# ScalarE writes the normalised rows of later norms, with a new order of 801 steps and new engine tables

### What is the reference?

```python
# layer 0: masked cross-attention, then a norm with gain and bias
out = attn @ Wo.T + bo
x = out + residual
mu = jnp.mean(x, axis=-1, keepdims=True)
var = jnp.mean((x - mu) ** 2, axis=-1, keepdims=True)
x = (x - mu) / jnp.sqrt(var + 1e-05) * ln_g + ln_b
# layer 1
h = _ln(x, ln1_g, ln1_b)
...                                  # q, k, v from h; rope on q and k; causal softmax
x = x + (a @ sa_wo + sa_bo)
h = _ln(x, ln2_g, ln2_b)
...                                  # q from h, k and v from the context; softmax
x = x + (a @ ca_wo + ca_bo)
h = _ln(x, ln3_g, ln3_b)
return x + (jax.nn.gelu(h @ fc1_w + fc1_b) @ fc2_w + fc2_b)
```

### What was edited?

The 12 "hat" steps go from VectorE to ScalarE, which computes `res * rstd + offset` with one scale and one offset for each row. GpSimd computes the offset, `-mean * rstd`, in two more operations after the power and before it signals. ScalarE's "keep" and TensorE's "pv" have one more wait each. GpSimd does 15 of the 32 weight multiplications in place of 26, VectorE 17 in place of 6. The number of causal cuts on each engine and the number of items turned by VectorE stay; which ones they are changes. TAKES is new throughout; its 801 letters are cut here.

```diff
 WEIGHS = (
-    ("pool", "dve", "pool", "dve", "dve", "pool", "pool", "dve"),
-    ("pool", "pool", "pool", "dve", "pool", "pool", "pool", "dve"),
-    ("pool", "pool", "pool", "pool", "pool", "pool", "pool", "pool"),
-    ("pool", "pool", "pool", "pool", "pool", "pool", "pool", "pool"),
+    ("pool", "dve", "pool", "dve", "dve", "dve", "pool", "dve"),
+    ("dve", "pool", "pool", "dve", "pool", "dve", "dve", "dve"),
+    ("dve", "pool", "dve", "pool", "dve", "dve", "pool", "dve"),
+    ("dve", "pool", "dve", "pool", "pool", "pool", "pool", "pool"),
 )
-TURNED_BY_DVE = (0, 2, 4)
+TURNED_BY_DVE = (0, 4, 10)
 CUTS = (
-    "pool", "pe", "pe", "pool", "pool", "pool", "pool", "pe",
-    "pool", "pool", "pool", "pool", "pool", "pool", "pool", "pe",
+    "pe", "pe", "pool", "pool", "pool", "pool", "pool", "pool",
+    "pool", "pe", "pool", "pool", "pool", "pool", "pool", "pe",
 )
 TAKES = (
-    "pppppppppvMpMMppppMMMMMMMMMMMppppvpMMAMMMMMAMAMMAAAMAMAApAMAAAMpMMMpMAvpAMAAAMcMAMMpccAApAMAcAAccAAc"
+    "ppppppppppvppppMpMMMMMMMvMMMMMMMMMpMMpppMMMMAMAMAMApAMAAAAMAAAAMMMAAMMppAMAMAApcMccAApMccMcAAAMAAvpA"
...
@@
+        offset = several(B, "offset", [P, T])
@@
-            def inverse_deviation(b, n):
+            def inverse_deviation(b, n, with_offset):
                 pool.wait_ge(var_ready[b], n)
-                pool.tensor_tensor(rstd[b][:], var[b][:], minus_half[:], ALU.pow).then_inc(rstd_ready[b], 1)
+                power = pool.tensor_tensor(rstd[b][:], var[b][:], minus_half[:], ALU.pow)
+                if with_offset:
+                    settle(power)
+                    settle(pool.tensor_tensor(offset[b][:], mv[b][:, :, 0], rstd[b][:], ALU.mult))
+                    power = pool.tensor_scalar(offset[b][:], offset[b][:], -1.0, None, ALU.mult)
+                power.then_inc(rstd_ready[b], 1)
@@ stats, on GpSimd
-                    inverse_deviation(b, a + 1 + k if a == LAYER0 else a + 2)
+                    inverse_deviation(b, a + 1 + k if a == LAYER0 else a + 2, a != LAYER0 or k == 1)
@@ on ScalarE
                 if kind == "keep":
+                    if k == 0 and n >= RING and (n - RING) // B == CROSS:
+                        act.wait_ge(v_full, V_AT[PLACE[("fc2", n - RING, 0)]] + 1)
...
+                if kind == "hat":
+                    act.wait_ge(rstd_ready[b], a + 2)
+                    for t in range(T):
+                        ins = act.activation(hat[n % RING][:, t, :], res[b][:, t, :], ACT.Identity,
+                                             bias=offset[b][:, t:t + 1], scale=rstd[b][:, t:t + 1])
+                    ins.then_inc(hat_ready, 1)
@@ on VectorE
-                if kind == "hat":
-                    normalised(n, a + 2).then_inc(hat_ready, 1)
@@ on TensorE
                 if kind == "pv":
                     bank, i, kt = STEPS[a][k]
                     place = pv_at(n, k)
+                    if k == 0:
+                        pe.wait_ge(v_out, V_AT[PLACE[("v", n, 0)]] + 1)
```

More of the change, by code:

```diff
@@ L195 @@
 TAKES = (
-    "pppppppppvMpMMppppMMMMMMMMMMMppppvpMMAMMMMMAMAMMAAAMAMAApAMAAAMpMMMpMAvpAMAAAMcMAMMpccAApAMAcAAccAAc"
[L197 to L203, removed]
+    "ppppppppppvppppMpMMMMMMMvMMMMMMMMMpMMpppMMMMAMAMAMApAMAAAAMAAAAMMMAAMMppAMAMAApcMccAApMccMcAAAMAAvpA"
+    "cAMMcApAAMvAMpMpcMMAAccpMMccpkApMMAcAAMMAMAMMAcAAcMMpMMMAAMMMMpAAMMMppMMMAMMAAMMMAcMcpMcMkAAMMMMMMcM"
+    "AMAAMMMMMvAAcpMAMAAccMMMMMMMAcMAMMMMpAMMMcMMMAcpMAMMAMMAMAMpMAMAAAAMAAcMAMMAAMAMMcAMAcAAMAvpAMMMAMMA"
+    "MMcAMAAMApAApMAMAMAMcMAAAAMAAMAcMAMAAAAMAAAAkAApAAcAAcAAAAAAMMMpAApMAMAMMAMAMMAMpMMMAMAMAMMAMMMAMAMM"
+    "AAcMAAMMAvAMMAAAAMAcMMAMAApMMAMAMAMMpAMAMMAAAMAMMcAAMAAAApAvcAAkcAAAAMAMAAApMAMMAAMAMMAMAMAAMMMAAMMA"
+    "MAApMAMMMAMAMMAMpApMAAMMAAMMMAAMAAcAMAMAMAMpAMMAMMAMMMMcAAMMcAMMMAAMAMAApAvAMAAcMAAMpAMAApAAcpAAcAAM"
+    "AAAAApAAAAcAAAMAcpMAAAMAAMAAAMApMAMAAAMAAAAAAAAAAMpAAMAMcpMAMcAAcMApMAMAApAMcMpAAAAvcMAApAMMvMAMMcpA"
+    "cAcMMpAAAMMcMMpMMAAAcpApAAAfAMvfAAAMMcAMMcMAMAMAAcMAMMAAMMcAAAAcAAMMfAAcAAAAAAAfAccAAAAAAcAcccfccfcf"
     "f"
```

### Where does the old version spend its time?

How to read it: one execution, slowest core, us unless ns; L and a number is a source line. 1 busy time by engine, 2 the same in 40 slices (tenths; PEclk the granted TensorE clock), 3 DMA queues, 4 the chain that set the end, 5 groups by cost and what they waited for, 6 DMA issues and landing times.

```text
span 471.0 us, 7795 instructions
## 1 busy us (share of the span) xinstructions
PE 373.8 (79%) x2864; PEld 196.6 (42%) x2864; DVE 311.9 (66%) x682; ACT 271.4 (58%) x379; POOL 222.4 (47%) x252
## 2 busy tenths in 40 slices
PE   3167987585579387999779996999889868899886
PEld 1044453242234144444344453545533534545354
DVE  3176879769979997978627971897741749181540
ACT  6863643156134421676745666566787868677642
POOL 8232677339549952556444644362654646010110
PEclk9577998689579867999979999999999999999999
DMA  6367330013103030030042003120121223100001
GB/s 194 111 182 246 90 109 13 0 49 123 34 6 100 1 98 2 6 102 1 15 125 68 1 1 106 33 77 9 40 66 21 64 59 100 26 19 6 22 1 45
DMA packets 36737, 27.96 MB, mean 59 GB/s; under 512 B 12495, under 2 KB 35727, under 8 KB 36444
## 3 DMA queue, kind: packets, MB, share of 16 engines
q1 hardware_dynamic: 36700, 27.47, 19.4%
HBM read 5.53 MB, written 1.05 MB: 14 GB/s over the span
## 4 chain that ended last, share of the span: by engine, by line
PE 41%; DVE 23%; ACT 14%; POOL 6%; DMA 6%; SPq 5%; issue 5%; ACTq 0%; DVEq 0%; POOLq 0%
PE ps_o L901 10%; DVE hat L668 8%; PE ps_v L842 7%; DVE negm L727 7%; PE ps_e L868 5%; ACT e L608 5%; SPq L428 4%; DMA q_flat<-m_tr 3%; PE ps_v L934 3%; PE ps_e L796 2%; DMA k_flat<-k 2%; PE ps_e L926 2%; PE ps_v L848 2%; PE ps_e L877 2%; PE ps_v L915 2%
## 5 line engine op out<-in xcount | busy, mean ns | idle before, releaser
L608 ACT ACTIVATE e<-ps_e 77x1024 f32<-77x1024 f32 (+2 forms) x192 | 148.9, 807 | 95.9 <-PE ps_e L868 41.0
L727 DVE TENSOR_REDUCE negm<-ps_v 128x6 f32<-128x462 f32 (+5 forms) x272 | 153.4, 614 | 61.3 <-PE ps_v L842 35.0
L901 PE MATMUL ps_o<-e,v_st 128*32 128x512 f32 (+3 forms) x768 | 83.2, 508 | 5.2 <-POOL e L531 1.9
L524 POOL TENSOR_TENSOR e<-e,weight_t 77x1024 f32<-77x1024 f32 x26 | 61.9, 2400 | 31.0 <-ACT e L608 31.0
L842 PE MATMUL ps_v<-k_flat,q_flat 125*128 125x512 bf16 (+3 forms) x256 | 63.3, 318 | 13.9 <-DVE negm L727 9.2
L531 POOL TENSOR_SCALAR_AFFINE_SELECT e<-e 128x256 f32<-128x256 f32 x96 | 39.7, 415 | 56.4 <-ACT e L608 55.6
L868 PE MATMUL ps_e<-q_flat,k_flat 128*128 128x512 bf16 (+3 forms) x256 | 55.4, 306 | 4.0 <-DMA q_flat<-m_tr 2.4
L668 DVE TENSOR_SCALAR hat<-res,mv,rstd 128x128 f32<-128x128 f32 x64 | 54.3, 908 | 3.0 <-POOL rstd L502 3.0
L367 POOL TENSOR_TENSOR rot<-rot,tab 128x512 f32<-128x512 f32 (+1 forms) x28 | 27.6, 1007 | 52.6 <-ACT rot L571 52.6
L502 POOL TENSOR_TENSOR rstd<-var,minus_half 128x4 f32<-128x4 f32 x16 | 16.7, 1043 | 64.3 <-DVE var L662 64.1
L848 PE MATMUL ps_v<-causal,ident 128*128 128x128 bf16 (+2 forms) x176 | 45.0, 256 | 0.0
(11 more groups left out here) (114 smaller groups left out, 539.0 us busy)
## 6 DMA issues: line engine op xcount, KB each, us to landing
q_flat<-q SPq DMA_DIRECT2D x108, 128.0 KB
k_flat<-k SPq DMA_DIRECT2D x36, 128.0 KB
kc_flat<-kc SPq DMA_DIRECT2D x72, 19.2 KB
w<-in_weights SPq DMA_DIRECT2D x1, 1088.0 KB, 5.5
h_tr<-in_x_t SPq DMA_DIRECT2D x4, 256.0 KB, 3.2
resb<-in_x SPq DMA_DIRECT2D x4, 256.0 KB, 4.8
tab<-in_rope SPq DMA_DIRECT2D x1, 1024.0 KB, 8.8
out<-res SPq DMA_DIRECT2D x4, 256.0 KB, 2.3
```

The costliest lines, as they stand in the source:

```text
L524: pool.tensor_tensor(both, both, weight_t[:, :].unsqueeze(1).broadcast_to([SK, 2, S]), ALU.mult)\
L608: act.activation(e[0:keys, place % 2, 2 * u:2 * u + 2, 0:cols], ps_e[0:keys, E_AT[at] % E_RING, :, 0:cols], ACT.Exp).then_inc(e_done, 1)
L727: dve.tensor_reduce(negm[n % RING][:, t, h:h + heads], src[:, 0:heads * keys].rearrange("p (h k) -> p h k", h=heads), AX_X, ALU.max, negat ...
L901: ins = pe.matmul(ps_o[32 * j:32 * j + 32, S - cols:S], v_st[n % RING][:, at_v:at_v + 32], e[:, place % 2, j, 0:cols], start=first, stop=l ...
```

### How long did it take before?

| what | value |
|---|---|
| median of 3 runs | 474.27 us (470.84 to 475.09) |
| the profiled execution: its time, its span | 472.73 us, 471.0 us |
| busy: TensorE, VectorE, ScalarE, GpSimd | 373.8, 311.9, 271.4, 222.4 us |
| TensorE busy in 60-120, 120-180, 180-240, 300-360 us | 42.09, 41.96, 55.33, 55.91 us of 60 |
| VectorE busy in the same stretches | 49.09, 56.03, 43.68, 38.78 us of 60 |
| granted clock in the same stretches | 0.87, 0.78, 0.93, 1.00 |
| share of the chain that ended last | TensorE 41%, VectorE 23% (of this L668 8.3%), ScalarE 14%, GpSimd 6% |

### What did the forecast say?

The prediction took VectorE to bound the layer-0 stage and TensorE later ones. Near 9 us from layer 0 and 1 us from the new order gave 474.3 - 10 = 464 us, range 449 to 477 us.

### Faster or slower?

The kernel now needs 5.0% less time.

The changed kernel takes 449.93 us (median, 447.74 to 450.36) against 473.44 us of the kernel before on the same chips: a ratio of 0.950, 95% interval 0.944 to 0.956. The profiled execution has a span of 448.6 us against 471.0.

What follows compares the result with a forecast made beforehand.

Steps and rivals of the forecast that it cites:

- the account of VectorE in layer 0: Layer-0 stage: VectorE, busy 56.03 of 60 us, loses slowed norms, gains 11 multiplications and ends about 20 us lighter over the kernel.
- The post-norms that stay should be slowed less; I put 5 us on that: Post-norms left on VectorE: slowed 5 us less, as GpSimd sheds 26.4 us of weight multiplications.
- The second norms of layer 0: Layer-0 hats moved to ScalarE: VectorE sheds about 5.5 us of plain time and most of their 16 us of slowing.
- I credit the new order with 1 us: Later stages, bound by TensorE (55.91 of 60 us): the new step order gains 1 us.
- Near 9 us on the path: Layer 0: second norms' shed time, less 17.1 us of multiplications, plus 5 us from post-norms, gives near 9 us.
- In later stages the removal of L668 and the longer hop roughly cancel: Later stages: VectorE's dropped norm instructions (L668) roughly offset each moved norm's wait of up to 2 us longer for its rows.
- The forecast's counter-case: Multiplications land on full VectorE, GpSimd still slows the rest, twelve longer hops stall ScalarE's exponentials: 480 us; slower given 0.15.
- GpSimd adds two small operations, at most 1.04 us each: GpSimd, each of 12 moved norms: two added operations, at most 1.04 us each, so its load hardly falls.

### Why was the prediction partly right and its size wrong?

The direction and the place were right. The prediction had VectorE as the bound of the layer-0 stage, its norms slowed where GpSimd multiplies, and later stages unchanged. ScalarE's copy of the last norm of layer 0, called the milestone here, starts at 229.84 us before and at 206.30 after, so 23.5 us are won up to it, and what follows takes 241.2 and 242.3 us. The main cause is that slowing: beside GpSimd's multiplications, groups of four norm instructions that need 1.1 us took up to 8.70 us, VectorE's score maxima queued behind them, and TensorE stopped and then ran at a lower clock. In the changed kernel no norm on VectorE takes more than 0.353 us an instruction. With GpSimd's multiplications cut to one column and nothing else changed, the old kernel took 437.71 us instead of 473.98, its milestone came 34.0 us earlier, and VectorE was busy 31.4 us less up to it. That shows how much of the layer-0 stage these multiplications set.

The size was wrong, 10 us forecast and 23.5 measured. The step that failed is the account of VectorE in layer 0: it took the slowed norms as a property of how much GpSimd multiplies, so it left most of the slowing on the post-norms in place and gave the new order and tables 1 us. Taken step by step:

- "The post-norms that stay should be slowed less; I put 5 us on that": measured 18.0 us. The four groups took 5.27, 7.24, 8.70 and 1.23 us, and took 1.12, 1.11, 1.11 and 1.12 us. What matters is not only that GpSimd has fewer multiplications, but where they stand: in the changed kernel GpSimd is idle at two of these norms and runs one short instruction (0.33 and 0.41 us) at each of the others. The old trace showed it already, as the fourth post_norm, beside cuts of 0.41 us alone, took 1.23 us. The post-norms took 22.4 us before, 12.1 with the new split of the multiplications alone, 11.9 with the new order alone and 4.5 with both.
- The second norms of layer 0 were to shed 5.5 us and most of 16 us of slowing: they took 16.9 us on VectorE, which is all that there was to shed. Four in a row need 1.12 us and not four times 0.346, as they overlap, so 4.5 us of it was plain time and 12.4 us slowing. The multiplications cost VectorE 20.8 us, more than the 17.1 us forecast, as they are slowed themselves (1.78 us for 1.22). Together these three terms make VectorE 14.0 us lighter where "near 9" was forecast.
- "I credit the new order with 1 us": the new order and tables with the norms left on VectorE took 0.969 of the old time, 13.6 us of the 23.5 at the milestone. A part of it that the forecast put at nothing is in the tables: a layer-0 item whose rotation and splitting VectorE did now belongs to GpSimd, which makes VectorE's share of such work up to the milestone 8.8 us instead of 13.2. Yet the order is no gain of its own: with the old split it took 0.996 of the old time, with 0.990 to 1.001 as its interval. With the new split it gained, and the two together gained about 1.5% more than the product of their ratios (0.984), so the fit of list and split is a part of the result.
- "Near 9 us on the path" treated VectorE's microseconds as worth one each on the path. In the changed kernel that holds well: VectorE was busy 158.8 us up to the milestone where it had been busy 179.6, so 20.8 of the 23.5 us are its work and 2.7 its idle time. Elsewhere it fails: with the new order and the old split VectorE was busy 9.7 us less and the milestone did not move. TensorE's granted clock from 120 to 180 us rose from 0.78 to 0.93; what the clock alone is worth was not measured.
- "In later stages the removal of L668 and the longer hop roughly cancel": true of the changed kernel, but not of the old order. With the twelve hats moved and the old order kept, the kernel took 487.84 us, 2.5% slower: layer 0 ended 8.4 us earlier and the rest took 264.3 us. The forecast's counter-case, hops that stall ScalarE's queue at 480 us, is what that kernel does. With only the four hats of layer 0 moved it took 468.21 us.
- "GpSimd adds two small operations, at most 1.04 us each": they took 0.20 and 0.23 us in most cases, and one took 1.17 us. In most norms the rows come 0.6 us later than the power, these two and the waits for each other together.

What stays open: why VectorE idles some 10 us longer in the new order with the old split, which is where the 15 us of slowed norms that it avoids are lost. The longer idle time was measured (61.1 us for 50.2 up to the milestone, and 57.2 for 47.5 once GpSimd's multiplications are cut); what in the list of steps makes it was not.

### What carries over to other kernels?

Read the shortest, median and longest of a line beside its mean: 0.333, 0.346 and 4.819 us with a mean of 0.908 is a line that is held up by a neighbour, and what it costs depends on when it runs as well as on how much the neighbour has to do. Place such VectorE instructions in GpSimd's gaps and put reads from PSUM beside GpSimd's work, and look at the engine's idle time afterwards: an order that avoided 15 us of slowed norms gained nothing, since VectorE waited 10.9 us longer in it. Moving one slowed instruction away can let the next one meet GpSimd: with all 16 norms on ScalarE the multiplication and addition behind four of them went from 5.7 to 12.8 us. A step moved to another engine takes its waits into that engine's queue, so look at what stands behind it there, and move the order with it: moving the twelve norms changed the time by about -10 us with the new order and tables and by +12 us with the old ones.

### What did the runs show of the hardware?

- VectorE's multiplication of 77x1024 took 1.21 to 1.22 us alone and up to 3.19 us beside GpSimd, whose own took 2.33 us at the shortest and 2.35 in the median.
- A norm instruction of 0.35 us on VectorE that began beside a GpSimd multiplication took some 2.4 us, and one that had two rotations of GpSimd right behind that multiplication took 4.82 us.
- GpSimd is held up too, where VectorE began first. In the changed kernel a multiplication of VectorE kept its 1.22 us, and GpSimd's power beside it took 1.92 us instead of 1.03:

```profile
111.06 1.22 DVE L714 TENSOR_TENSOR e<-e,weight_t 77x1024 f32<-77x1024 f32 x1
111.23 1.92 POOL L503 TENSOR_TENSOR rstd<-var,minus_half 128x4 f32<-128x4 f32 x1 [0.38 <-DVE var L676]
```

- Instructions with two SBUF inputs are held up as well, 0.69 to 2.83 us, while maxima read from PSUM beside GpSimd kept their 0.55 us.
- The power on 128x4 takes GpSimd 1.03 us, a multiplication of the same 128x4 0.20 us.
- ScalarE writes 128x128 rows in 0.48 us an instruction, but four in a row take 1.65 us, and none of the 48 in the changed kernel took more than 0.506 us, whatever GpSimd did.
